# Attention tiles taken in pairs: 16-bit operations of two tiles, logarithms in place, V from DRAM, nine of sixteen roundings on VectorE

**Trace summary.** The page is one execution under the profiler, slowest core; times in us unless marked ns, Lnnn a source line. Parts: engine busy times, 40 slices in busy tenths (PEclk is TensorE's granted clock), DMA queues, the critical chain, the costliest instruction groups (busy, mean ns, idle before and its releaser), DMA issues. The chain is left out here.

```text
span 5683.6 us, 82677 instructions
## 1 busy us (share of the span) xinstructions
PE 4318.2 (76%) x17294; PEld 1532.6 (27%) x17295; DVE 4793.5 (84%) x12246; ACT 3684.7 (65%) x4307; POOL 775.2 (14%) x949
## 2 busy tenths in 40 slices
PE   1157677777768888888888888888888833699999
PEld 0022100000002222222222222222222212686678
DVE  4682799999989999999999999999999977535555
ACT  1136444444449999999999999999999912211111
POOL 6300122222210000000000000000000000250035
PEclk9986555555555555555555555555555555699999
DMA  3202000000003333333333333333333303422233
GB/s 61 39 1 38 11 6 6 6 6 6 6 12 73 72 73 72 72 73 73 72 73 73 73 71 73 73 73 71 73 73 73 72 6 87 131 70 74 77 93 100
DMA packets 914358, 324.83 MB, mean 57 GB/s; under 512 B 828481, under 2 KB 901282, under 8 KB 914018
## 3 DMA queue, kind: packets, MB, share of 16 engines
q1 hardware_dynamic: 892802, 280.13, 23.4%
q0 software_dynamic: 21504, 44.07, 3.1%
HBM read 64.52 MB, written 58.20 MB: 22 GB/s over the span
## 5 line engine op out<-in xcount | busy, mean ns | idle before, releaser
L890 PE MATMUL rem<-lev,ident 128*128 128x512 f16 x1536 | 942.0, 613 | 453.1 <-ACT sq L926 276.4
L993 DVE SCALAR_TENSOR_TENSOR ex<-sq,sc,pw 128x1024 f32<-128x1024 f32 x768 | 988.2, 1287 | 49.3 <-ACT sq L926 49.3
L624 PE MATMUL sps<-kpair,st 16*128 16x512 f16 x1536 | 780.6, 616 | 282.6 <-DVE rx L655 267.7
L891 PE MATMUL rem<-halv,mident 128*128 128x512 f16 x1536 | 971.8, 633 | 0.0
L951 ACT ACTIVATE lnp<-ex,esum 128x1024 f32<-128x1024 f32 x768 | 882.3, 1149 | 0.0
L926 ACT ACTIVATE sq<-rem,sc 128x1024 f32<-128x1024 f32 x768 | 855.7, 1114 | 23.1 <-PE rem L891 4.0
L638 ACT ACTIVATE dab<-sps 128x512 f32<-128x512 f32 x768 | 458.5, 597 | 604.8 <-PE sps L624 604.8
L900 PE MATMUL scp<-st 16*128 16x512 f16 x1536 | 790.2, 616 | 27.0 <-DMA st<-qk_scr 27.0
L933 ACT ACTIVATE rat<-lnp 128x1024 uint16<-128x1024 f32 x768 | 810.3, 1055 | 0.1
L943 ACT ACTIVATE a<-scp,nbst,sc 128x1024 int16<-128x1024 f32 x480 | 576.2, 1200 | 3.4 <-PE scp L900 3.4
L652 DVE CUSTOM_DVE_ANT_0 sums<-sps,dab 128x512 f32<-128x512 f32 x768 | 525.1, 684 | 22.8 <-ACT dab L638 17.2
(11 more groups left out here) (260 smaller groups left out, 5350.6 us busy)
## 6 DMA issues: line engine op xcount, KB each, us to landing
xs_scr<-zero SPq DMA_DIRECT2D x17, 768.0 KB, 6.7
xr<-xs_scr SPq DMA_DIRECT2D x136, 96.0 KB, 1.9
ys_scr<-yo SPq DMA_DIRECT2D x136, 96.0 KB, 1.6
trb<-rmu SPq DMA_TRANSPOSE x768, 3.1
qk_scr<-qk SPq DMA_DIRECT2D x128, 48.0 KB, 1.7
st<-qk_scr SPq DMA_DIRECT2D x96, 64.0 KB, 2.0
st<-qk_scr POOLq DMA_DIRECT2D x96, 64.0 KB, 2.3
x_scr<-xT SPq DMA_DIRECT2D x16, 384.0 KB, 3.5
```

The source lines that it names most:

```text
L624: ins = pe.matmul(sps[n % 4][:, c, :], stage[u][:, 0, n * P:(n + 1) * P], kpair[u][:, c, :], start=True, stop=True)
L890: pe.matmul(rem[:, cs], ident16[:, :], lev[m % 4][:, cs], start=True, stop=False)
L891: ins = pe.matmul(rem[:, cs], mident[:, :], halv[m % 4][:, cs], start=False, stop=True)
L993: v.scalar_tensor_tensor(out=ex[m % 2][:, :], in0=sq[m % 2][:, :], scalar=s(KAPPA), in1=pw2[m % 2][:, :].bitcast(BF16), op0=ALU.add, op1=A ...
```

**Old kernel.**

| what | value |
|---|---|
| median of 3 runs | 5685.34 us |
| the profiled execution: its own time, its span | 5685.29 us, 5683.6 us |
| busy over the span: PE, DVE, ACT, POOL | 76%, 84%, 65%, 14% |
| window 1650 to 4600 us, which holds the loop: PE, DVE, ACT busy | 2427.49, 2872.85, 2855.45 of 2950.00 us |
| window 2500 to 3500 us: PE, DVE, ACT busy | 842.61, 983.08, 993.32 of 1000.00 us |
| granted TensorE clock, 1050 to 4600 us | 0.50 |
| window 2500 to 4500 us: tiles of 128 x 1024 squared | 535 in 2000 us |
| rounding of one tile: on ScalarE x480, on VectorE x288, mean | 1200 ns, 1341 ns |
| square, ratio, logarithm of one tile on ScalarE, mean | 1114, 1055, 1149 ns |
| `halv`, `lev`, `rmu`, `pw` on VectorE, mean | 545, 485, 429, 422 ns |
| transpose DMA x768, issue to landing, median | 3.1 us |

**Reference program.**

```python
def _int_exp(x_int, sf):
    x0_int = jnp.floor(ln2 / sf)                      # ln2 = -0.6931, n = 30
    x_int = jnp.maximum(x_int, n * x0_int)
    qf = jnp.floor(x_int / x0_int)
    r = x_int - x0_int * qf
    exp_int, exp_sf = _int_polynomial(r, sf)          # r * (r + b) + c
    exp_int = jnp.maximum(jnp.floor(exp_int * 2.0 ** (n - qf)), 0.0)
    return (exp_int, exp_sf / 2.0 ** n)

def log_int_softmax(x, sf, bits=BITS_S):              # bits = 4
    x_int = x / sf
    x_int = x_int - x_int.max(axis=-1, keepdims=True)
    exp_int, _ = _int_exp(x_int, sf)
    exp_sum = exp_int.sum(axis=-1, keepdims=True)
    ratio = jnp.where(exp_int > 0.0, exp_sum / jnp.maximum(exp_int, 1.0), BIG)
    rounds = round_ln(jnp.maximum(jnp.round(ratio), 1.0))   # nearest power of two
    qlog = jnp.clip(rounds, 0.0, 2.0 ** bits - 1.0)
    return jnp.where(rounds >= 2.0 ** bits, 0.0, 2.0 ** (-qlog))

attn, a_scale = fq_act(jnp.einsum('bhnd,bhmd->bhnm', q, k) * attn_scale)   # 8 bits over the whole tensor
attn = log_int_softmax(attn, a_scale)
out = jnp.einsum('bhnm,bhmd->bhnd', attn, v)
```

**Patch.** The loop goes over pairs of tiles. The 16-bit operations on VectorE (`lev`, `halv`, `pw2`, `rmu`, the mask of `trb`), the exponential on ScalarE and the transpose DMA take both tiles of a pair at once; remainders, squares, exponentials with their sum, and logarithms are still one operation for each tile, with the same single `rem` in PSUM. Logarithms are written in place into `ex`, and the exponential that reads them waits until both are written. VectorE does nine of 16 roundings: tile 1 of each pair, and tile 0 too of the fourth of the eight pairs of a loop round. V is stored to DRAM behind the projection and loaded from there, one head at a time. `vall` is freed before the loop. Lines that are left out move names and waits accordingly, and the removed lines of the steps are those printed above.

```diff
--- before.py
+++ after.py
@@ buffers and semaphores
+    v_scr = nc.dram_tensor("v_scr", (BH, P, TPB * HD), F16, kind="Internal").ap()
...
@@ storing V behind the projection
+                        sp.wait_ge(s_vfree, b * 4 + 6)
+                        sp.dma_start(v_scr[ds(b * H, H), :, :].rearrange("h p x -> p h x"),
+                                     vall[:, ds(b * H, H), :, :].rearrange("p h a d -> p h (a d)")).then_inc(s_vs, 16)
+                    sp.wait_ge(s_vs, B * 16)
...
@@ the buffers of the loop
             vst = [sb6(f"vst{k}", [P, TPB, HD], F16) for k in range(2)]
             nbst = [sb6(f"nbst{k}", [P, TPB], F32) for k in range(2)]
-            a16 = [sb6(f"a16_{k}", [P, N], I16) for k in range(2)]
-            lev = [sb6(f"lev{k}", [P, N], F16) for k in range(4)]
-            halv = [sb6(f"halv{k}", [P, N], F16) for k in range(4)]
-            pw2 = [sb6(f"pw2{k}", [P, N], I16) for k in range(2)]
+            a16 = [sb6(f"a16_{k}", [P, 2, N], I16) for k in range(2)]
+            lev = [sb6(f"lev{k}", [P, 2, N], F16) for k in range(2)]
+            halv = [sb6(f"halv{k}", [P, 2, N], F16) for k in range(2)]
+            pw2 = [sb6(f"pw2{k}", [P, 2, N], I16) for k in range(2)]
             sq = [sb6(f"sq{k}", [P, N], F32) for k in range(2)]
-            ex = [sb6(f"ex{k}", [P, N], F32) for k in range(2)]
-            esum = [sb6(f"esum{k}", [P, 2], F32) for k in range(4)]
-            lnp = [sb6(f"lnp{k}", [P, N], F32) for k in range(2)]
-            rat = [sb6(f"rat{k}", [P, N], U16) for k in range(2)]
-            rmu = [sb6(f"rmu{k}", [P, N], BF16) for k in range(4)]
-            RT = 4
-            trb = [sb6(f"trb{k}", [P, TPB, P], BF16) for k in range(RT)]
+            ex = [sb6(f"ex{k}", [P, 2, N], F32) for k in range(2)]
+            esum = [sb6(f"esum{k}", [P, 2, 2], F32) for k in range(2)]
+            rat = [sb6(f"rat{k}", [P, 2, N], U16) for k in range(2)]
+            rmu = [sb6(f"rmu{k}", [P, 2, N], BF16) for k in range(2)]
+            trb = [sb6(f"trb{k}", [P, 2 * TPB, P], BF16) for k in range(2)]
+            s_vl = [sem6(f"s2_v_loaded{k}") for k in range(2)]
...
-            GRP = 16
-            ITER = BH * TPB // GRP
+            GRP = 2 * HP
+            ITER = BH * HP // GRP
...
-            LVL, HLV, POW, REM, EXP_, LOG, RATIO, BITS, TRN, WGT, SUM, COPY = 0, 1, 2, 2, 2, 3, 4, 5, 5, 8, 9, 10
-            ON_VECTOR = (1, 4, 6, 9, 12, 14)
+            LVL, HLV, POW, REM, EXP_, LOG, RATIO, BITS, TRN, WGT, SUM, COPY = 1, 1, 1, 2, 2, 3, 3, 4, 4, 5, 6, 7
+            ON_VECTOR = [2 * n + 1 for n in range(GRP)] + [6]
...
@@ sync
                     def step(i, n, on):
                         if on(TRN):
                             m = (n - TRN) % GRP
+                            sp.wait_ge(s_rmu, pair(i, n, TRN) + 1)
                             sp.sem_inc(s_seen, 1)
+                            wait_from(sp, s_av, pair(i, n, TRN) - 1)
                             sp.sem_inc(s_seen, 1)
+                            sp.dma_start_transpose(trb[m % 2][:, :, :], rmu[m % 2][:, :, :].rearrange("p t n -> p (t n)")
+                                                   ).then_inc(s_tr[m % 2], 16)
                     pipelined(step, sp, TRN)
...
@@ gpsimd
+                        g.dma_start(vst[u][:, :, :].rearrange("p a d -> p (a d)"),
+                                    v_scr[ds(bh, 1), :, :].rearrange("a p x -> p (a x)")).then_inc(s_vl[u], 16)
                     for u in range(2):
+                        put_qk(u, u)
                         put_bias(u, u)
...
@@ tensor
+                    def remainder(i, n, t):
+                        m = (n - REM) % GRP
+                        if t == 0:
+                            pe.wait_ge(s_hv, pair(i, n, REM) + 1)
+                        wait_from(pe, s_sq, tile(i, n, REM, t))
+                        for c in range(2):
+                            cs = slice(c * 512, (c + 1) * 512)
+                            pe.matmul(rem[:, cs], ident16[:, :], lev[m % 2][:, t, cs], start=True, stop=False)
+                            ins = pe.matmul(rem[:, cs], mident[:, :], halv[m % 2][:, t, cs], start=False, stop=True)
+                        ins.then_inc(s_rm, 1)
+                    def scores(i, n, t):
+                        u, q = divmod(2 * n + t, TPB)
+                        if q == 0:
+                            pe.wait_ge(s_ld[u], i * 16 + 16)
+                        wait_rounded(pe, i, n, 1, t)
+                        for c in range(2):
+                            ins = pe.matmul(scp[t][:, c * 512:(c + 1) * 512], stage[u][:, 0, q * P:(q + 1) * P],
+                                            stage[u][:, 1, c * 512:(c + 1) * 512], start=True, stop=True)
+                        ins.then_inc(s_sc, 1)
+                    def weighted(i, n):
+                        m = (n - SUM) % GRP
+                        u, h = divmod(m, HP)
+                        pe.wait_ge(s_w, pair(i, n, SUM) + 1)
+                        if h == 0:
+                            pe.wait_ge(s_vl[u], (i if n >= SUM else i - 1) * 16 + 16)
+                            wait_from(pe, s_avf, head(i, n, SUM))
+                        for t in range(2):
+                            for q in range(TPB):
+                                ins = pe.matmul(avp[:, 2 * h + t, :], trb[m % 2][:, t * TPB + q, :], vst[u][:, q, :],
+                                                start=(q == 0), stop=(q == TPB - 1))
+                        ins.then_inc(s_av, 1)
                     def step(i, n, on):
                         if on(REM):
+                            remainder(i, n, 0)
                         if on(0):
+                            scores(i, n, 0)
                         if on(SUM):
+                            weighted(i, n)
+                        if on(REM):
+                            remainder(i, n, 1)
+                        if on(0):
+                            scores(i, n, 1)
                     pipelined(step, pe, SUM)
...
@@ scalar
+                    def square(i, n, t):
+                        act.wait_ge(s_rm, tile(i, n, REM, t) + 1)
+                        wait_from(act, s_e, tile(i, n, REM, t) - 1)
+                        act.activation(sq[t][:, :], rem[:, :], ACT.Square, scale=-1.0, bias=s(SQB)).then_inc(s_sq, 1)
+                    def rounded(i, n, t):
+                        u, q = divmod(2 * n + t, TPB)
+                        if q < 2:
+                            act.wait_ge(s_nb, i * 2 + u + 1)
+                        act.wait_ge(s_sc, tile(i, n, 0, t) + 1)
+                        wait_from(act, s_lev, pair(i, n, 0) - 1)
+                        act.activation(a16[n % 2][:, t, :], scp[t][:, :], ACT.Identity, scale=s(C_ATT),
+                                       bias=nbst[u][:, q:q + 1]).then_inc(s_a, 1)
                     def step(i, n, on):
                         if on(REM):
+                            square(i, n, 0)
+                        if on(0) and 2 * n not in ON_VECTOR:
+                            rounded(i, n, 0)
+                        if on(REM):
+                            square(i, n, 1)
                         if on(LOG):
+                            m = (n - LOG) % 2
+                            act.wait_ge(s_is, pair(i, n, LOG) + 1)
+                            for t in range(2):
+                                act.activation(ex[m][:, t, :], ex[m][:, t, :], ACT.Ln, scale=esum[m][:, 1, t:t + 1]).then_inc(s_ln, 1)
+                            act.wait_ge(s_ln, tile(i, n, LOG, 1) + 1)
+                            wait_from(act, s_rmu, pair(i, n, RATIO) - 1)
+                            act.activation(rat[m][:, :, :], ex[m][:, :, :], ACT.Exp, scale=-1.0).then_inc(s_r, 1)
...
@@ vector
+                    def rounded(i, n, t):
+                        u, q = divmod(2 * n + t, TPB)
+                        v.wait_ge(s_nb, i * 2 + u + 1)
+                        v.wait_ge(s_sc, tile(i, n, 0, t) + 1)
+                        wait_from(v, s_lev, pair(i, n, 0) - 1)
+                        v.tensor_scalar(a16[n % 2][:, t, :], scp[t][:, :], s(C_ATT), nbst[u][:, q:q + 1],
+                                        ALU.mult, ALU.add).then_inc(s_ad, 1)
+                    def exponent(i, n, t):
+                        m = (n - EXP_) % 2
+                        v.wait_ge(s_sq, tile(i, n, EXP_, t) + 1)
+                        if t == 0:
+                            v.wait_ge(s_p, pair(i, n, EXP_) + 1)
+                            wait_from(v, s_r, pair(i, n, EXP_) - 1)
+                        v.scalar_tensor_tensor(out=ex[m][:, t, :], in0=sq[t][:, :], scalar=s(KAPPA),
+                                               in1=pw2[m][:, t, :].bitcast(BF16), op0=ALU.add, op1=ALU.mult,
+                                               accum_out=esum[m][:, 0, t:t + 1]).then_inc(s_e, 1)
                     def step(i, n, on):
+                        if on(COPY) and (n - COPY) % HP == HP - 1:
```

(167 more changed lines are left out.)

6 lines of the change are left out of this document (removed).

**Effect.** New time over old: 1.0454, so slower.

The changed kernel takes 5943.45 us (median of 4 runs, 5941.35 to 5946.78) against 5685.41 us before: 258 us slower, ratio 1.0454, 95% interval 1.0436 to 1.0473. The prediction was 6030 us, range 5900 to 6130.

The account below looks back on a forecast made before the run. ScalarE's path from one pair's start to the next was to set the time: 8.3 us instead of 7.46, 320 us over 384 pairs. 5685 + 320 + 25 (VectorE's chain, pipeline ends) is 6030 us, range 5900 to 6130.

Parts of the forecast that it names:

- ScalarE's gap: Between a pair's two squares ScalarE, with one rounding or none, waits for TensorE's second remainder, idling some 0.9 us a pair.
- The sum: ScalarE's steps from one pair's start to the next: 8.3 us instead of 7.46, 320 us over 384 pairs.
- the double exponential: ScalarE's one exponential for both tiles, behind the two logarithms: 1.9 us a pair.
- the gap between the squares: On ScalarE, from one square's end to the next's start, four matmuls at the lower clock level: 2.04 us.
- a square: ScalarE's square of a remainder, counted once beside the gap in the pair's time: 1.12 us.
- the logarithms: On ScalarE behind the squares: first logarithm 1.04 us, second with the wait for its end 1.2 us.
- pipeline ends: Deeper ends of the loop's pipeline, in some 25 us added together with VectorE's chain.
- VectorE's chain: VectorE's rounding of tile 1 waits for scores behind the second remainder; its chain of about 8.1 us nearly fills the pair.
- The work alone: In the loop, by work alone, without the order, a tile would take up to 0.2 us less.
- About as much: VectorE gains roundings of 1.34 us and loses about as much in fixed costs of its 16-bit operations.
- The other side: Full TensorE clock in the loop: pair about 7.1 us, kernel 5550 us; faster by over 0.2% given 0.1.

Follow-up runs that it names:

- the best order: Changed kernel, TensorE: remainder 0, scores 1, remainder 1, scores 0 (first in one step), product with V; ScalarE: both logarithms between squares; 5555.74 us.
- all four reordered kernels: Changed kernel with one logarithm between squares, 5849.63 us; scores of tile 1 early, 5942.35; both, 5613.42; the best order, 5555.74.

**Why the prediction was right, and what was mis-sized.**

**The cause.** The order of the work around the single PSUM buffer `rem`, not the amount of work, makes the changed kernel slower. It takes 5943 us against 5685; with the same operations in another order (both logarithms between ScalarE's two squares, the scores of tile 1 ahead of TensorE's second remainder) it takes 5556 us. In the order of the change, ScalarE waits in each pair of tiles for TensorE's second remainder, 403.5 us over the loop, where only 4.0 us of such waits stood before.

**ScalarE's gap, foreseen.** The prediction said that both squares of a pair would stand close together on ScalarE, while TensorE can put the second remainder into `rem` only after the first square, so that ScalarE would idle about 0.9 us in each pair. The trace shows 0.88 to 0.89 us in most pairs, and 1.98 us in the one of eight in which ScalarE rounds nothing. Four matmuls of 512 columns at the granted clock of 0.50, the lower level, start 0.40 to 0.43 us apart and take most of the 1.98 us between the end of one square and the start of the next. The Trainium skill, TensorE: Matmul & The Clock Gate, section on the back-to-back issue gap, gives N / 1.2 ns at the lower clock level, 427 ns for 512 columns; the trace agrees with 0.43 us.

**The sum, right in kind and high in size.** The prediction added up ScalarE's steps from one first square to the next: 8.3 us a pair, measured 8.15. The time for the double exponential was mis-sized at 1.9 us (start to start 1.82), the gap between the squares at 2.04 (1.98), a square at 1.12 (1.10); the logarithms held. This makes 0.16 us a pair, some 60 us. Another 25 us were added for pipeline ends and VectorE's chain, and nothing of them shows: the pairs alone make 260 us, and 258 were measured. The two together are most of the 87 us by which 6030 us was too high.

**VectorE's chain, seen and taken as secondary.** The prediction said that a rounding waiting for scores behind the second remainder would give VectorE a chain of about 8.1 us that "nearly fills the pair too". In the changed kernel it is indeed secondary: with the scores of tile 1 made ahead of the second remainder, and nothing else changed, the chain was broken and the kernel took 5942 us, the same within its runs. But it is a second closed loop, through TensorE's order back to itself, and it shows once the first is gone: 7.8 us in five of eight pairs and 8.05 to 8.17 us in three. With one logarithm moved into ScalarE's gap, and nothing else, only 94 us came back (5850 us); with both alterations 330 us did (5613 us). Whoever had mended only the gap that the prediction named would have found the kernel still 2.9% slower than before.

**The work alone.** The prediction had VectorE lose in fixed costs about what it gains in roundings, and put the work alone at up to 0.2 us a tile less, up to 154 us in all. In the best order VectorE is busy throughout and sets the pair at 7.13 us, against 7.48 for two tiles before, when ScalarE was busy 99%. So the change holds a gain in work, 129 us of it measured, and the order turned it into a loss. "About as much" was a little pessimistic for VectorE: before, it was busy 98% of 7.48 us, some 7.35 us for two tiles, so its work fell by some 0.2 us a pair.

**The other side.** The prediction's strongest way to a faster kernel was the full TensorE clock in the loop, for 5550 us. It did not come: the granted clock was 0.50 with TensorE 77% busy, as it was in all four reordered kernels (75 to 85% busy). That the best order took 5556 us is no support for it, since its clock was 0.50 too.

**Left open.** How much of the gain in work comes from each part (roundings, pairs, V from DRAM) was not tried apart. Nor was a second `rem` buffer tried, which would let TensorE write one remainder while the other is read.

**What to carry to other kernels.**

When two tiles are taken together in engines of fixed order, follow a single buffer around: from the reader that frees it, through the writer, back to the reader, and through every instruction that stands behind the writer in its engine's order. Add distances between starts along each closed path, count all the paths, and put independent work of the same engine into each wait; a gap filled alone may bring little where a second loop is as long. Work taken off an engine inside such a wait, as the roundings here, buys nothing until the wait is gone: where ScalarE rounded nothing, the pair still took 8.12 us.

**What the runs showed of the hardware.**

TensorE stayed at a granted clock of 0.50, the lower of its two levels, through the whole loop in every kernel, also in the best order, where it was 85% busy with waits of 0.8 to 1.4 us for a square in between. In the stretch behind the loop the profile shows 0.9, with TensorE busy 9 tenths or more. On VectorE, the 16-bit operations with constants took 422 and 429 ns (1024 elements), `lev` with one operand from SBUF as its scalar 485, and `halv` with two 545; with 2048 elements they took 684, 688, 745 and 808. Some 60 ns for each such operand, whatever the length, would account for these differences; that is an estimate from these means, and it was not isolated.
